# First-stage attention on halves by image pair, and the last stage's units grouped by two

**Profile.** How to read it: one execution, slowest core, us unless ns; L and a number is a source line. 1 busy time by engine, 2 the same in 40 slices (tenths; PEclk the granted TensorE clock), 3 DMA queues, 4 the chain that set the end, 5 groups by cost and what they waited for, 6 DMA issues and landing times. The chain is left out here.

```text
span 655.7 us, 11747 instructions
## 1 busy us (share of the span) xinstructions
PE 549.6 (84%) x4978; PEld 298.4 (45%) x4978; DVE 356.7 (54%) x586; ACT 285.9 (44%) x392; POOL 148.3 (23%) x148
## 2 busy tenths in 40 slices
PE   3999999978799794878877877767997897799994
PEld 2544357854322394867867742324323234322221
DVE  2439902044555455887785737455236696622534
ACT  2532222222743125999898636443572102233221
POOL 9800000002000200498876900006003002000000
PEclk9999999999999998699897997886999999799998
DMA  7000000002000103455453100110002000000000
GB/s 273 2 2 1 2 0 1 0 1 93 1 0 1 29 1 115 180 199 182 148 191 107 60 17 0 46 39 1 0 1 103 0 1 0 1 0 1 0 17 16
DMA packets 7988, 30.09 MB, mean 46 GB/s; under 512 B 864, under 2 KB 2176, under 8 KB 7552
## 3 DMA queue, kind: packets, MB, share of 16 engines
q1 hardware_dynamic: 7936, 29.34, 12.9%
HBM read 28.67 MB, written 0.67 MB: 45 GB/s over the span
## 5 line engine op out<-in xcount | busy, mean ns | idle before, releaser
L978 PE MATMUL PS<-GX,OH 128*128 128x64 f16 x2304 | 79.5, 200 | 22.7 <-DVE OH L1140 16.4
L978 PEld LDWEIGHTS PS<-GX,OH 128*128 128x128 f16 x2304 | 77.1, 103 | 27.3 <-issue 13.9
L1861 DVE TENSOR_SCALAR HID<-PS,wbuf 128x512 f32<-128x512 f32 x32 | 23.8, 750 | 48.5 <-PE PS L1760 48.5
L1065 ACT ACTIVATE DIST<-BC,wbuf 128x2048 f16<-128x2048 f16 x24 | 48.0, 2000 | 3.4 <-DMA BC<-idx_dram 1.5
L1068 ACT ACTIVATE OH<-DIST 128x2048 f16<-128x2048 f16 x24 | 45.9, 1911 | 1.7 <-PE PS L978 1.0
L1140 DVE TENSOR_SCALAR OH<-BC,wbuf 128x2048 f16<-128x2048 f16 x48 | 43.9, 937 | 2.4 <-DMA BC<-idx_dram 2.4
L399 PE MATMUL PS<-T,DG 128*32 128x512 f32 x384 | 41.6, 593 | 0.7 <-DVE T L604 0.7
L913 POOL TENSOR_TENSOR V<-SQ 128x512 f32<-128x512 f32 x18 | 27.5, 1530 | 61.2 <-DVE SQ L1151 60.2
L610 DVE SCALAR_TENSOR_TENSOR D<-QKVP,wbuf,D 128x1024 f32<-128x1024 f32 x27 | 34.5, 1285 | 8.9 <-ACT D L524 8.1
L144 PE MATMUL PS<-X,wconst 128*128 128x512 f32 x32 | 20.6, 778 | 22.0 <-DMA wconst<-pack_dram 8.4
L163 ACT ACTIVATE SQ<-PS 128x512 f32<-128x512 f32 x16 | 9.6, 597 | 66.2 <-PE PS L144 66.2
(11 more groups left out here) (305 smaller groups left out, 983.1 us busy)
## 6 DMA issues: line engine op xcount, KB each, us to landing
BC<-idx_dram SPq DMA_DIRECT2D x36, 512.0 KB, 4.0
wbuf<-pack_dram SPq DMA_DIRECT2D x1, 2468.0 KB, 11.4
wbuf<-pack_dram SPq DMA_DIRECT2D x1, 1656.0 KB, 6.6
wbuf<-pack_dram SPq DMA_DIRECT2D x1, 1494.5 KB, 6.0
wbuf<-pack_dram SPq DMA_DIRECT2D x1, 820.0 KB, 12.9
wbuf<-pack_dram SPq DMA_DIRECT2D x1, 732.0 KB, 4.1
wbuf<-pack_dram SPq DMA_DIRECT2D x1, 602.5 KB, 4.7
wconst<-pack_dram SPq DMA_DIRECT2D x1, 567.5 KB, 6.0
```

What stands on the lines that cost most here:

```text
L978: mm = pe.matmul(o, OH[:, s % NOH, qh, t * P:(t + 1) * P], src, start=(qh == 0 and part == 0), stop=(qh == 1 and part == 1))
L1065: after_act(act, act.activation(DIST[:, :], BC[:, s % NBC, :], ACT.Abs, bias=wt("negq1")))
L1861: dve.tensor_scalar(HID[:, n % 4, :], bank(2 + n % 4), wt("b1_3", 2 * e + m, 1), 0.0, ALU.add, ALU.max).then_inc(hid_in_v, 1)
```

**Old kernel.**

- median of 3 runs: 655.5 us (653.53 to 657.64)
- the profiled execution, its span: 657.52 us, 655.7 us
- TensorE matmuls, weight loads: 549.6 us (84%), 298.4 us (45%)
- VectorE, ScalarE, GpSimd: 356.7 us (54%), 285.9 us (44%), 148.3 us (23%)
- 40 to 87 us (depthwise blocks, keys of scale zero): TensorE 46.15 us busy, VectorE 34.60 us
- 87 to 155 us (rest of the attention): TensorE 61.49 us busy, weight loads 45.37 us, VectorE 15.40 us
- 566 to 610 us (first part of the last stage's units): TensorE 44.00 us busy, VectorE 14.51 us, ScalarE 14.53 us

**Computes.**

```python
# first block (x: 8 x 64 x 16 x 16, heads of 8 channels)
qkv = conv1x1(x, qkv_w, qkv_b)                                      # 192 channels
s3 = conv1x1(depthwise3x3(qkv) + dw3_b, pw3_w, groups=8) + pw3_b
s5 = conv1x1(depthwise5x5(qkv) + dw5_b, pw5_w, groups=8) + pw5_b
for scale in (qkv, s3, s5):                                         # per image and head
    q, k = relu(q), relu(k)
    vk = einsum('bhdn,bhen->bhde', concat(v, ones), k)
    out = einsum('bhde,bhen->bhdn', vk, q)
    att = out[..., :-1, :] / (out[..., -1:, :] + 1e-15)
x = x + conv1x1(concat(att of the three scales), proj_w, proj_b)

# last block (x: 2048 tokens of 64 channels, 8 experts)
idx = argmax(softmax(x @ gate_w + gate_b)); kept = position in its expert < capacity
hmid = relu(x @ w1[idx] + b1[idx])                                  # 256 hidden channels
y = (hmid @ w2[idx] + b2[idx]) * (probability * kept)
```

**Change tried.**

- Keys and values, queries, masked products, inverses and projection of the first stage are split by halves of 64 rows (and columns), placed side by side on TensorE's array. Keys and values go by units of two image pairs, a bank per half; their bias rows come from one tile of bfloat16 parts (BPARTS), in one broadcast matmul per bank, where a matmul per 128 pixels stood.
- Scale zero's queries get matmuls of their own, ahead of the T units; its masked products and denominators stand between the convolutions, and VectorE's mask and inversion ahead of or between the edge taps.
- The convolutions go by tasks (5x5 and 3x3 in turn). The fourth 3x3 block, which had one tap left, is gone; VectorE adds that tap.
- The last stage runs up matmuls of two pairs and then down matmuls of two pairs, with eight hidden buffers in place of four; ScalarE's copies of the one-hot transposes and scales come three of its units later.

```diff
-BLOCKS = [(5, 0, 0), (5, 0, 2), (5, 2, 0), (5, 2, 2), (3, 1, 1), (3, 1, 3), (3, 3, 1), (3, 3, 3)]
+BLOCKS = [(5, 0, 0), (5, 0, 2), (5, 2, 0), (5, 2, 2), (3, 1, 1), (3, 1, 3), (3, 3, 1)]
...
                 pe.wait_ge(w_in[1], 16)
+                pe.wait_ge(ln_done, 2)
                 for j in range(3):
                     for h in range(2):
-                        if (j, h) == (0, 0):
-                            pe.wait_ge(ln_done, 2)
                         pe.matmul(bank(QBANK[2 * j + h]), wt("wq3", j * P, P), window(YP, 2 + 8 * h, 2, 8),
                                   start=True, stop=True).then_inc(qkv_ps, 1)
+                for h in range(2):
+                    for g in range(2):
+                        a = C * g
+                        src = window(YP[a:a + C], 2, 2).rearrange("p r (w b) -> p r w b", b=NB)[:, :, :, 2 * h:2 * h + 2]
+                        mm = pe.matmul(bank(g)[C * h:C * h + C, :], wt("wq3", a, C, a, a + C), src,
+                                       start=True, stop=True, tile_position=(a, C * h))
+                mm.then_inc(q_ps, 1)
 
                 for u, (j, hf, c) in enumerate(TUNITS):
                     r0, nr = TROWS[c]
-                    if u < 4:
-                        if u == 0:
-                            pe.wait_ge(prepared, BIAS_SET)
-                        else:
-                            pe.wait_ge(qkv_in, 2 * u)
+                    if u == 0:
+                        pe.wait_ge(prepared, BIAS_SET)
+                        pe.wait_ge(q_ready, 2)
...
-                def kv_group(s, g):
-
-                    n = 4 * s + g
-                    if n >= 2:
-                        pe.wait_ge(kv_ready, n - 1)
-                    elif n == 0:
+                def kv_unit(s, u):
+
+                    pair_of = kv_pair(s, u)
+                    if (s, u) == (0, 0):
                         pe.wait_ge(t_act, 18)
                         pe.wait_ge(t_dve, 18)
                         pe.wait_ge(prepared, Y_SET)
-                    o = bank(n % 2)
-                    for i in range(2):
-                        half = o[:, i * 2 * P:(i + 1) * 2 * P]
-                        for j in range(1 if s == 0 else 3):
-                            if s == 0:
-                                src = Y[:, g * PIX + i * P:g * PIX + (i + 1) * P]
-                            else:
-                                src = by_pixel((D3, D5)[s - 1][j][:, :])[:, i * P:(i + 1) * P, g]
-                            w = wt("wkv") if s == 0 else wt("pwkv", ((s - 1) * 3 + j) * 2 * P, 2 * P)
-                            pe.matmul(half, src, w, start=(j == 0), stop=False)
-                        mm = pe.matmul(half, ONE3[0:96, :], BK[0:96, s * 2 * P:(s + 1) * 2 * P], start=False, stop=True)
+                    elif s == 2:
+                        pe.wait_ge(att_ready, 2)
+                    elif pair_of == (0, 1):
+                        pe.wait_ge(kv_ready, 2 if s == 0 else 4)
+                    for g in range(2):
+                        a = C * g
+                        part = BPARTS[a:a + C, 3 * C + s * P:3 * C + (s + 1) * P].rearrange("p (o c) -> p o c", o=1).broadcast_to([C, 4, P])
+                        pe.matmul(bank(pair_of[g]), ONEB[a:a + C, :], part, start=True, stop=False, tile_position=(a, 0))
+                    for h in range(2):
+                        for i in range(2):
+                            for j in range(1 if s == 0 else 3):
+                                for g in range(2):
+                                    a, b = C * g, u + 2 * h
+                                    if s == 0:
+                                        src = Y[a:a + C, b * PIX + i * P:b * PIX + (i + 1) * P]
+                                        w = wt("wkv", 0, None, a, a + C)
+                                    else:
+                                        src = by_pixel((D3, D5)[s - 1][j][a:a + C, :])[:, i * P:(i + 1) * P, b]
+                                        w = wt("pwkv", ((s - 1) * 3 + j) * 2 * P, 2 * P, a, a + C)
+                                    w = w.rearrange("p (o g c) -> p o g c", o=2, g=2)[:, :, g, :]
+                                    mm = pe.matmul(bank(pair_of[g])[:, (2 * h + i) * P:(2 * h + i + 1) * P], src, w,
+                                                   start=False, stop=(h == 1 and i == 1 and (j == 2 or s == 0)), tile_position=(a, 0))
                     mm.then_inc(kv_ps, 1)
 
-                def depthwise(j, k, n, done):
+                def conv(t):
...
+                    for n in range(2):
+                        if t >= 3:
+                            pe.wait_ge(conv_in, 2 * (t - 3) + n + 1)
+                        for i in blocks:
+                            dy, dx = BLOCKS[i][1:]
+                            for q in range(4):
+                                g, hf = q // 2, q % 2
+                                src = window(T[:, (j * 2 + hf) * 2 + g], dy + 8 * n, dx, 8)
+                                mm = pe.matmul(bank(DBANK[t % 3] + n)[32 * q:32 * q + 32, :], DG[:, (2 * j + hf) * NBLK + i, :], src,
+                                               start=(i == blocks[0]), stop=(i == blocks[-1]), tile_position=(0, 32 * q))
+                        mm.then_inc(conv_ps, 1)
...
                 def vk(s):
 
                     pe.wait_ge(kv_ready, 4 * s + 4)
                     if s:
                         pe.wait_ge(ones_set, s)
-                    for bp in range(2):
-                        n = 2 * s + bp
-                        if n >= 2:
-                            pe.wait_ge(vk_ready, n - 1)
-                            if bp == 1:
-                                pe.wait_ge(den_out, s)
+                        pe.wait_ge(vk_ready, s)
+                    for n in range(4):
                         for i in range(2):
-                            for half in range(2):
-                                kv = KV[s][:, 2 * bp + i, half, :]
-                                mm = pe.matmul(bank(6 + n % 2)[:, i * 129:(i + 1) * 129], kv[:, 0:P], kv[:, P:257],
-                                               start=(half == 0), stop=(half == 1))
-                        mm.then_inc(vk_ps, 1)
+                            for h in range(2):
+                                mm = pe.matmul(bank(VBANK[s])[C * h:C * h + C, n * 65:(n + 1) * 65], KV[s][:, n, i, C * h:C * h + C],
+                                               KV[s][:, n, i, P + 65 * h:P + 65 * h + 65], start=(i == 0), stop=(i == 1),
+                                               tile_position=(0, C * h))
+                    mm.then_inc(vk_ps, 1)
 
                 def den(s):
 
-                    pe.wait_ge(vk_ready, 2 * s + 2)
+                    pe.wait_ge(vk_ready, s + 1)
                     pe.wait_ge(q_ready, 2 * s + 2)
-                    for bl in range(NB):
-                        mm = pe.matmul(bank(7, PIX)[32 * bl:32 * bl + 32, :], KSUM[:, s, bl, :], QR[s][:, bl * PIX:(bl + 1) * PIX],
-                                       start=True, stop=True, tile_position=(0, 32 * bl))
+                    if s:
+                        pe.wait_ge(den_out, s)
+                    for n in range(4):
+                        mm = pe.matmul(bank(NBANK[s], PIX)[32 * n:32 * n + 32, :], KSUM[:, s, n, :], QR[s][:, n // 2, :, n % 2],
...
+                def numerators(s):
+                    if s < 2:
+                        pe.wait_ge(q_ready, 2 * s + 4)
+                    else:
+                        pe.wait_ge(num_out, 4)
+                    for n in range(4):
+                        g, u = n // 2, n % 2
+                        mm = pe.matmul(bank(4 + g)[:, u * PIX:(u + 1) * PIX], VK[:, s, n, :], QR[s][:, g, :, u], start=True, stop=True)
+                        if u:
+                            mm.then_inc(num_ps, 1)
+
+                def inverse(s):
+                    pe.wait_ge(den_inv, s + 1)
+                    pe.wait_ge(kv_ready, min(4 * s + 8, 12))
+                    if s:
+                        pe.wait_ge(att_ready, 2 * s)
+                    for u in range(2):
+                        for g in range(2):
+                            n = 2 * g + u
+                            r = 32 * n
+                            mm = pe.matmul(bank(2 * u + g, PIX), wt("headspread", n * P, P, r, r + 32), RD[r:r + 32, :],
+                                           start=True, stop=True, tile_position=(r, 0))
+                    mm.then_inc(inv_ps, 1)
...
                 def queries(s):
-                    for h in range(2):
-                        if s == 2:
-                            pe.wait_ge(q_ready, 3 + h)
-                        for j in range(3):
-                            mm = pe.matmul(bank(4 + h), wt("pwq", ((s - 1) * 3 + j) * P, P), (D3, D5)[s - 1][j][:, h * HC:(h + 1) * HC],
-                                           start=(j == 0), stop=(j == 2))
-                        mm.then_inc(q_ps, 1)
+                    if s == 2:
```

(191 more changed lines are left out.)

168 lines of the change are left out of this document (65 added, 103 removed).

**Effect.** The kernel now needs 3.9% less time.

The changed kernel took 629.94 us (median of 4 runs, 628.74 to 631.14) against 654.53 us of the kernel before beside it: a ratio of 0.9614, 95% interval 0.9583 to 0.9645. The forecast of 630 us met the total. Whether its terms did is another matter, and the two traces answer that.

A forecast was written before the change was run, and what follows sets the result against it. TensorE was taken to bound the kernel in the first stage's attention and the last stage's loop. Terms of -5.2, -2.8, -21, +2.5 and -3 made about -29.5 us; strided operands give back perhaps 4: 630 us, range 616 to 643.

The forecast's parts named there:

- The tail: End of the first stage, from the second scale's queries on: about 67.5 us before, forecast 21 us less.
- queries: First stage's tail: queries on four quarters take 2.6 us a scale instead of 5.4, 5.4 us less in two scales.
- scale zero's masks and denominator out of it: First stage's tail: scale zero's masks and denominator leave it, worth 4.5 us.
- numerators, inverses and the waits up to the last division: First stage's tail: the prediction said the inverses and masks lose some 5 us.
- from there on: First stage's tail, behind the last division: the projection shrinks from 5.2 to 0.9 us.
- Keys that hang on strided weight loads, two half loads at a time: Keys and values on image-strided columns: twice as many half loads, two at a time, 12 us a scale against 12.9, 2 us less in both.
- The reserve of 4 us for strided moving operands: Strided moving operands, which no profile row prices, give back perhaps 4 us of the gain.
- the blocks 5.2 us less: First stage's depthwise blocks: 48 of 384 matmuls go, about 5.2 us, while VectorE's three added taps still fit beside.
- scale zero's keys 2.8 us less: First stage: the first scale's keys, taken as halves beside each other, lose about 2.8 us.
- The start of the tiles: First stage: the blocks' tiles start 2.5 us later, since their first banks wait for scale zero's queries.
- The last stage: Last loop: 0.25 us a pair lost at changes between up and down matmuls; half over 32 pairs about 4, counted 3.

**Why the prediction came true, and where its terms did not.**

The changed kernel took 629.94 us against 654.53; 630 us had been forecast. The main cause is the end of the first stage (its tail): from the second scale's queries to the start of the next stage it took 46.65 us in place of 67.58, 20.9 us less. By the two traces some 12.5 us of that come from matmuls that now run beside each other on parts of the array: the queries on four quarters 4.7 us, the inverses on four groups of rows 3.9, the projection and its waits 2.8, the masked products 1.1. About 5.7 us come from the new order (scale zero's masks out of the tail 3.4, shorter waits ahead of the inverses 2.3) and 2.6 from fewer bias matmuls in the keys. Of these, the place of the masks was tested by a run of its own; the others are read from the traces. That parts of the array really work at the same time was tested on the keys: with the two halves of the second and third scale's keys one after the other, and nothing else changed, the kernel took 653.73 us and the tail 68.9 us, as long as before the change. The last stage's new order gave another 5 us.

- **The tail: 21 us less were forecast, less 4 for strided operands; 20.9 were measured.** The parts, by the starts of the matmuls: queries 10.4 to 5.7 us (-4.7, forecast -5.4); keys 25.7 to 23.1 (-2.6, forecast -2); scale zero's masks and denominator out of it -3.4 (forecast -4.5); numerators, inverses and the waits up to the last division 15.7 to 9.9, with the other masked products 4.7 to 3.6 (-6.9 together, forecast -5); from there on 6.5 to 3.1 (-3.4, forecast about -4.3). The mechanism was right and the sizes in part: the inverses were worth more (0.65 us a scale in place of 2.0), the queries and the masks less. The projection behind the last division shrank from 5.4 to 1.4 us, nearly as forecast, but the next stage started 0.7 us later behind it.
- **Keys that hang on strided weight loads, two half loads at a time: right.** 48 half loads of a unit took 5.68 us, 0.237 us a pair, where 0.25 had been read for a whole load of before. (The whole loads of before started 0.23 us apart: the 1.48 us of six include the last one's own 0.33.) With weights read contiguously the 48 took 2.86 us and the kernel 619.32 us, though on other pixels than the reference's. With the halves in turn a load took about 0.22 us, at a granted clock of 1.00 and of 0.50 alike. So a load of 64 rows is as slow as one of 128, and splitting gains nothing on the loads: 48 loads 0.23 us apart became 48 pairs 0.23 us apart, and the keys only lost bias matmuls, four a scale in place of eight.
- **The Trainium skill, "TensorEngine Tiling (Array Packing)", section "Key Properties",** says that different tiles can load weights and multiply in parallel. The trace agrees: 38 half loads in 4 us in pairs, 10 or 11 in 2 us in turn.
- **The reserve of 4 us for strided moving operands was the wrong size.** Four queries that read pairs of elements at a stride of four start 0.45 us behind the four before, where four of the projection, of the same shape and contiguous, start 0.43 us apart; numerators that read every second element start 0.227 us apart, in the kernel before, contiguous, 0.215. That is some 0.6 us in all. By groups, the queries took 2.9 us a scale where 2.6 was counted, and the numerators 2.0, no more than before (2.1).
- **The step that failed: the blocks 5.2 us less, scale zero's keys 2.8 us less.** That stretch lost 1.5 us, not 8.0. The 6.5 us between them can be accounted for to within a few tenths. Scale zero's keys, 3.1 us: they took 4.9 us in place of 4.6, since their second unit waited 1.37 us until ScalarE had emptied the first one's banks and then ran at a granted clock of 0.52; with banks of its own both units took 2.3 us. The first blocks behind them, in part still at that clock, some 0.6 us. The masked products and denominators of scale zero that moved into the stretch, 1.8 us: the forecast took them out of the tail and put their cost in the new place at nothing. And the dropped block, 1.2 us: that its taps still fit on VectorE was true of VectorE's total, not of its order. The second scale's queries need the last 3x3 tap, which VectorE reaches only behind nine taps of a 5x5 task, and TensorE stood idle for 1.96 us. With the fourth 3x3 block back on TensorE the kernel took 634.50 us, and the stretch 4.0 us more, not 5.2.
- **The start of the tiles: 2.5 us forecast, 2.6 measured** from the first projections to the first tile unit, by scale zero's own queries and the wait for them to leave the banks. Another 1.3 us lie ahead of that; the start of those projections ran from 17.99 to 21.25 us in the traces after the change, so this is spread.
- **The last stage: 3 us forecast, 5.3 measured; right cause, too small.** With one pair's order put back and everything else kept, the stage took 106.0 us again and the kernel 634.27. The forecast split 0.25 us of gaps a pair and took half. But two pairs went from 4.56 to 4.22 us: the second up matmul follows the first without the gap, and so do the second down matmuls. The same section of "TensorEngine Tiling (Array Packing)" in the Trainium skill says that a change of tiling mode drains TensorE. The up matmuls are on tiles of 64 rows and the down matmuls on 64 columns, and 16 changes there and back fewer gave 5.0 us, 0.31 us each; the trace agrees that a change has a price. Whether the drain is all of it, or weights that load behind the matmuls ahead of them have a part, no run separates.

The sum came out at 630 us because misses cancelled: 6.5 us too much for the blocks and scale zero's keys, and 1.45 us at the start, stood against 3.9 us in the tail, where the reserve was hardly needed, 2.3 us more in the last stage and the spread between executions. That was luck: a total that is met is no proof of its terms.

**What to carry to other kernels.**

Splitting a block-diagonal matmul into halves beside each other pays where the moving columns set the pace, as in the queries (5.4 to 2.9 us a scale); where weight loads set it, it keeps the pace as long as the halves alternate, and loses a factor of nearly two if they come in turn. Look at the layout of the weights first: reading them contiguously was worth another 10.6 us here, in a kernel that left out bringing the right pixels together, which no run prices. When work goes from a busy engine to one with room, check at which instruction the other waits for it, not the sum of both.

**What the runs showed of the hardware that was not expected.**

- A TensorE that the profile shows as busy all the time can still be granted the lower clock. With the two halves of the keys one after the other, and so only one half of its rows at work at a time, it was 100% busy from 102.00 to 112.40 us, and the granted clock was 0.50 (1.2 GHz), after 1.00 (2.4 GHz) at the start of the units and in the paired work ahead of them. Busy here includes matmuls that wait for their weights: 48 of them took 11.0 us, where contiguous weights, in pairs, brought 48 in 2.9. Busy time of the engines in that stretch, the clock third from the end:

```profile
102.00:112.40 10.40, 10.40 (x53) 10.25 (x51) 0.00 (x0) 1.21 (x4) 0.00 (x0) 0.50 0.00 0
```

- After waits of nearly the same length the clock fell in one execution and not in another: queries behind 1.96 us of idle ran at 1.00 and took 2.9 us; behind 1.97 us of idle, in the kernel with the second unit's own banks, at 0.62 and took 4.5. In four other traces with such a wait (1.96 to 1.98 us) they took 2.9 as well. The Trainium skill, "TensorE: Matmul & The Clock Gate", section "What's actually happening", says that the clock follows what TensorE has lately done, counted without regard to where a kernel begins. That it can come out one way or the other agrees with these two traces; no run here shows why.

- A granted clock of 1.00 near the start of a trace is not always borne out by the pace. In the profiled execution of the kernel with scale zero's masks in the tail, the first projections, twelve matmuls of one shape, started 0.85 us apart up to 25.64 us and 0.43 us apart behind that, the ratio of the two clock levels, and the profile shows 1.00 for both stretches. That cost 2.2 us there (7.59 us in place of 5.39), as much as many of the differences read above.
